# Adding gathered rows to edge rows in two instructions, and the relu behind it in the same two halves

**Profile.** One profiled execution on the slowest core, in us unless ns is written; L12 is line 12 of the kernel. 1 busy time (PEld: TensorE's weight loads), 2 busy tenths in 40 slices (PEclk: granted clock), 3 DMA queues, 4 the chain that ended last, 5 costly groups with the idle time before them and its releaser, 6 DMA issues.

```text
span 1275.5 us, 20498 instructions
## 1 busy us (share of the span) xinstructions
PE 992.4 (78%) x6178; PEld 766.6 (60%) x6178; DVE 1087.0 (85%) x1432; ACT 628.0 (49%) x1349; POOL 923.1 (72%) x851
## 2 busy tenths in 40 slices
PE   0006789887888888888889888888888888888884
PEld 0005576666666665766666666667666757666662
DVE  7937798898999899989988898999898989998982
ACT  4412455454545455554545454546455454545553
POOL 5467777777777777777777777777777777777700
PEclk9999898898999899989998899999898899998996
DMA  9342545353544444454444454444445454444410
GB/s 254 153 145 51 134 126 143 107 147 103 154 129 121 132 122 134 122 140 123 139 118 132 110 142 133 119 133 119 133 121 138 114 151 119 135 133 119 115 31 7
DMA packets 173442, 159.53 MB, mean 125 GB/s; under 512 B 19811, under 2 KB 151411, under 8 KB 173411
## 3 DMA queue, kind: packets, MB, share of 16 engines
q1 hardware_dynamic: 146819, 104.66, 28.0%
q0 software_dynamic: 26592, 54.51, 16.9%
HBM read 148.81 MB, written 10.29 MB: 125 GB/s over the span
## 4 chain that ended last, share of the span: by engine, by line
POOL 66%; issue 21%; DVE 7%; ACT 2%; PE 2%; DMA 1%; DVEq 0%; POOLq 0%; SPq 0%; ACTq 0%
POOL S L491 66%; ACT MM L511 1%; DVE zM L751 1%; DVE MM L759 1%; DVE MM L680 1%; DVE S L780 1%; DVE xnm L674 1%; DVE MM L683 1%; DMA hn_rows<-MM 1%; DMA S<-hn_rows,gidx 0%; DMA S<-in_x 0%; DVE oT L802 0%; DVE xmv L671 0%; PE DN L959 0%; PE DN L961 0%
## 5 line engine op out<-in xcount | busy, mean ns | idle before, releaser
L491 POOL DMA_INDIRECT S<-hn_rows,gidx x831 | 890.6, 1072 | 269.5 <-issue 252.9
L959 PE MATMUL DN<-OH,ex 128*128 128x128 f32 x1662 | 330.7, 281 | 10.5 <-DVE S L780 10.3
L961 PE MATMUL DN<-OH,S 128*128 128x128 f32 x1662 | 325.6, 278 | 0.0
L959 PEld LDWEIGHTS DN<-OH,ex 128*128 128x128 f32 x1662 | 259.3, 197 | 17.9 <-DVE S L780 17.8
L961 PEld LDWEIGHTS DN<-OH,S 128*128 128x128 f32 x1662 | 257.2, 195 | 0.0
L751 DVE TENSOR_TENSOR_SCAN zM<-cap,MM,zM 128x1920 f32<-128x1920 bf16 (+1 forms) x56 | 234.0, 4178 | 12.1 <-PE zM L939 9.1
L952 PE MATMUL MT<-MM,negI 128*128 128x512 f32 (+1 forms) x444 | 234.6, 612 | 0.0
L759 DVE TENSOR_TENSOR_SCAN MM<-cap,zM 128x1920 f32<-128x1920 bf16 (+1 forms) x56 | 230.2, 4110 | 0.0
L565 ACT ACTIVATE ex<-MT 128x512 f32<-128x512 f32 x222 | 120.0, 566 | 146.1 <-PE MT L952 146.1
L950 PEld LDWEIGHTS MT<-ident,MM 128*128 128x128 f32 x831 | 107.4, 151 | 128.1 <-issue 104.9
L939 PE MATMUL zM<-ident,MM 128*128 128x128 f32 x831 | 131.0, 309 | 57.2 <-ACT MM L554 56.5
(11 more groups left out here) (106 smaller groups left out, 897.3 us busy)
## 6 DMA issues: line engine op xcount, KB each, us to landing
S<-in_edge_attr SPq DMA_DIRECT2D x55, 960.0 KB, 5.8
cap<-cap_row SPq DMA_DIRECT2D x56, 480.2 KB
S<-hn_rows,gidx POOLq DMA_INDIRECT x831
xw<-xh_rows SPq DMA_DIRECT2D x56, 64.0 KB, 1.9
hw<-hn_rows SPq DMA_DIRECT2D x56, 64.0 KB, 2.0
out_rows<-res SPq DMA_DIRECT2D x56, 64.0 KB
S<-in_x SPq DMA_DIRECT2D x4, 768.0 KB, 6.9
xh_rows<-S SPq DMA_DIRECT2D x4, 768.0 KB, 4.1
```

Source lines behind the costliest of these rows:

```text
L491: gp.indirect_dma_start(S[:, c.row, j, :], None, hn_dram[:, :], bass.IndirectOffsetOnAxis(ap=gidx[:, c.slot, j:j + 1], axis=0)).then_inc(s ...
L959: pe.matmul(DN[:, 0:P], ex[:, c.par, j, :], OH[:, c.par, j, :], start=(j == 0), stop=(j == c.tiles - 1), skip_group_check=True)
L961: ins = pe.matmul(DN[:, P:2 * P], S[:, c.msg, j, :], OH[:, c.par, j, :], start=False, stop=(j == c.tiles - 1), skip_group_check=True)
```

**Old kernel.**

| | us |
|---|---|
| time, median of 3 runs | 1278.64 (1277.71 to 1282.61) |
| profiled execution, its own time | 1277.33 |
| its span in the profile | 1275.5 |
| VectorE busy | 1087.0 (85%) |
| TensorE busy | 992.4 (78%) |
| GpSimd busy | 923.1 (72%) |
| ScalarE busy | 628.0 (49%) |

**Reference program.**

```python
msg    = jax.nn.relu(hn[src] + edge_attr) + EPS
logits = msg * t
seg_max = jax.ops.segment_max(logits, dst, num_segments=N)
ex     = jnp.exp(logits - seg_max[dst])
denom  = jax.ops.segment_sum(ex, dst, num_segments=N)
alpha  = ex / (denom[dst] + 1e-16)
agg    = jax.ops.segment_sum(msg * alpha, dst, num_segments=N)
out    = agg + hn
...    # an MLP with a layer norm inside (128 -> 256 -> 128), then x + y
```

**Change tried.** The addition of one chunk becomes two instructions, over tiles 0 to 7 and 8 to 14, one right behind the other; each raises the semaphore by one, so GpSimd waits for twice the count. The relu becomes two instructions over the same halves, each waiting for its half of the addition, and each half of the logits waits for its half of the relu.

```diff
@@ gpsimd, turn
                 else:
-                    gp.wait_ge(s_add, c.k - RING + 1)
+                    gp.wait_ge(s_add, 2 * (c.k - RING + 1))
@@ scalar
             def relu(c):
-
-                act.wait_ge(s_add, c.k + 1)
-                act.activation(S[:, c.msg, 0:c.tiles, :], S[:, c.msg, 0:c.tiles, :], ACT.Relu).then_inc(s_relu, 1)
+                for n, (a, b) in enumerate(c.halves):
+                    act.wait_ge(s_add, 2 * c.k + n + 1)
+                    act.activation(S[:, c.msg, a:b, :], S[:, c.msg, a:b, :], ACT.Relu).then_inc(s_relu, 1)
...
             def logits(c, n):
-                act.wait_ge(s_relu, c.k + 1)
+                act.wait_ge(s_relu, 2 * c.k + n + 1)
@@ vector, add_rows
-                n = c.tiles
-                v.tensor_tensor(S[:, c.msg, 0:n, :], S[:, c.msg, 0:n, :], S[:, c.row, 0:n, :], ALU.add).then_inc(s_add, 1)
+                for a, b in c.halves:
+                    v.tensor_tensor(S[:, c.msg, a:b, :], S[:, c.msg, a:b, :], S[:, c.row, a:b, :], ALU.add).then_inc(s_add, 1)
```

**Predicted.** GpSimd's gathers were taken to set the pace, then VectorE's list: 41 us of VectorE's waits less 3 us of extra instructions less a few us of remaining waits, about 33 us gained, gave 1246 us, between 1235 and 1262 us.

**Outcome.** Run time went down by 2.7%.

| | before | after |
|---|---|---|
| time, median, us | 1279.41 (1277.71 to 1282.61) | 1245.0 (1244.99 to 1245.78) |
| span of the profiled execution, us | 1275.5 | 1243.2 |
| VectorE busy, us | 1087.0 | 1091.8 |
| GpSimd busy, us | 923.1 | 875.1 |

The ratio is 0.9725, with a 95% interval of 0.9703 to 0.9746. The 1279.41 is the median with one more run of the kernel before, taken beside the runs of the change.

The account below looks back on a forecast made before the run.

Parts of the forecast that it names:

- The hold, read from one turn of the profile: A gather starting inside VectorE's undivided addition stands still until it ends: 2.41 us, costing 1.47 us more.
- About 1 us less per chunk, up to 56 us off GpSimd: Dividing the addition holds a gather up by about 1 us less in each of 56 chunks, up to 56 us.
- Not all of it reaches the end, VectorE comes next: Once VectorE's waits for gathers, about 41 us over the loop, are gone, its own list sets the pace; gain about 33 us.
- The other side: Two additions hold GpSimd off as one did; nothing saved, 3 us of extra instructions, 1282 us; no separate chance given.

**Why the prediction was right, and which term was off.**

The main cause: a gather that starts while VectorE runs a long instruction with both operands in SBUF stands still until that instruction ends (2.77 us instead of 0.94 in one addition), and before the change GpSimd's gathers set the pace, with 66% of the chain that ended last. Cutting the addition into two instructions lets most of these gathers through at the seam between the two, which took 48.0 us off the gathers (890.6 to 842.6 us). VectorE's own list then set the pace, so that 34 us of it reached the end: 1279.41 to 1245.0 us, with 1246 us forecast.

- **The hold, read from one turn of the profile: right.** The forecast read that a gather inside the undivided 2.16 us addition took 2.41 us instead of 0.94 and ended 0.82 us after it. A kernel with the divided addition alone, the relu undivided, took 1247.51 us at a ratio of 0.9723, against 0.9725 for the whole change, so the addition is the cause and the relu adds nothing. Making the other such instruction long, the multiplication that had always been in two halves, brought the time back up to 1268.04 us. And moving one operand of the one-hot comparison from PSUM to SBUF made a gather under that instruction go from 0.94 to 2.45 us (all 52 that started under it were held, against none of 100) and the time 1325.61 us. The Trainium skill, page "SBUF — State Buffer", section "Who interferes with whom", says that a VectorE instruction with two SBUF inputs contends with a GpSimd instruction that reads SBUF, and one with at most one SBUF input, outside its two-port modes, does not.
- **"About 1 us less per chunk, up to 56 us off GpSimd": the mechanism right, the term mis-sized.** The gathers shrank by 48.0 us, but only by 35.1 us under the additions themselves, 0.65 us a chunk (1.43 to 0.78). Another 11.9 us came from the multiplications (26.5 to 14.6), which the change does not touch and for which the forecast had nothing; that the sum came as near to 56 us is in part luck. The forecast took one turn's gather, which starts in the first half, for all. A gather that starts 0.2 us into the addition does save 0.9 us (2.77 to 1.84 us); one that starts at the seam or later is held for the second half as before (1.85 us, from 1.20 us into the pair) and saves nothing.

- **"Not all of it reaches the end, VectorE comes next": right, and it is why the time was met.** The error of 8 us on GpSimd's side did not show, because the gain was capped by VectorE's waits for gathers. The forecast had 41 us of these in the loop, 3 us of extra instructions and a few us of remaining waits. From 120 us on, these waits sum to 41.5 us before and 4.9 after. Over the whole span VectorE idled 35.6 us less ahead of the addition (63.6 to 28.0) and 2.2 us less ahead of the forward scan (12.1 to 9.9), and was 4.8 us longer busy (1087.0 to 1091.8): 33.0 us, and the span fell by 32.3. The last gather ended 47.9 us earlier (1212.49 to 1164.56 us), the last addition only 34.2 us earlier (1226.88 to 1192.70). A kernel with the addition in four instructions left the gathers alone (843.2 us) but made VectorE's list 24.8 us longer, and its span was 25.3 us longer.

- **The other side, that GpSimd gets its turn only when VectorE pauses:** it did not come. Under the pair the gather ended inside the second half, and the pair took 2.23 us against 2.16 for the one instruction.

Where VectorE takes over can be estimated from two of the kernels. With the multiplication undivided GpSimd still held the largest share of the chain (42%), with gathers of 877.8 us and a span of 1265.5; the span of the change is 22.3 us shorter. If each us of gathers is one of the span, gathers below an estimated 855 us in sum bring no more, and the change went 13 us past that. Between the kernel before and this one the span moved less, 10.0 us for 12.8 us of gathers; at that rate it is an estimated 849 us.

**What to carry to other kernels.**

Where GpSimd's gathers set the pace, look for the VectorE instructions under which single gathers are long, and cut those in two or keep one of their operands in PSUM (here an operand moved from PSUM to SBUF cost some 80 us); judge the saving over many turns, since a gather saves time only if it starts before the seam. Cap the forecast by the wait of the engine that comes next: here 48 us came off one engine and 32 us off the span, and the smaller number was in the waits of the kernel before. More and shorter pieces are not better by themselves: four held two gathers instead of one, and made VectorE's loop longer.

**What the runs showed of the hardware that was not expected.**

With the addition in four instructions, VectorE idled about 3 us ahead of the forward scan once in six turns, at the distance of one pass of its loop (470.04 and 593.97 us), where the change with two has 0.44 or 0.45 us at that place; the waits are put down to "issue", 21.9 us in 7 of them from 300 to 1100 us. In the same execution one of the two instruction queues moved 54 packets and 0.44 MB instead of 19 and 0.16 MB. That VectorE's longer loop (12 instructions more in each pass) is loaded again at every pass would explain both, but no run tried it by itself.

The hold is very uneven in these traces. A gather that started 0.05 us ahead of the addition (531.01 against 531.06 us) took its 0.94 us, and the pair took the same 2.23 us as beside a held one. Where a gather started 0.02 to 0.04 us after the addition, it was not held either, but VectorE was, by 0.06 us: the seven such additions of the kernel before took 2.22 or 2.23 us and every other full one 2.16, and the seven such pairs after took 2.29 us where the others took 2.23 to 2.25. At the same place in the loop the kernel with the undivided multiplication has its gather 0.2 us ahead of the pair, and the pair takes 2.23 us. One of them before, and one after:

```profile
585.73 2.22 DVE L775 TENSOR_TENSOR S<-S 128x1920 f32<-128x1920 f32 x1 [0.17 <-issue]
585.76 0.94 POOL L491 DMA_INDIRECT S<-hn_rows,gidx  x1 [0.30 <-issue]
```

```profile
571.07 2.29 DVE L775 TENSOR_TENSOR S<-S 128x1024 f32<-128x1024 f32 x2 [0.17 <-issue]
571.11 0.94 POOL L491 DMA_INDIRECT S<-hn_rows,gidx  x1 [0.30 <-issue]
```

The section "SBUF: two separate sides" of the same page of the Trainium skill says that whichever of the two starts first has the shared ports for its whole instruction while the other fully blocks; no run here shows VectorE blocked for the 0.94 us of a gather, but only for 0.06 us.
